# A post-norm decoder layer: two chained layer norms computed from one pass of statistics, with their places on the engines changed

### Which function is being tuned?

```python
def _layernorm(x, axis=-1, eps=1e-05):
    m = jnp.mean(x, axis=axis, keepdims=True)
    v = jnp.var(x, axis=axis, keepdims=True)
    return (x - m) / jnp.sqrt(v + eps)

# in the last attention (_L0_ffn_ref), n = t // e_cnt rows for each e
xn = _layernorm(xe, norm_w, norm_b)     # (x - mu) * rsqrt(var + EPS) * w + b
m = d // 2 ** e
xm = xn[..., :m]                        # q, k, v = xm @ {q,k,v}_w[:, :m].T + bias
...
outs.append(out + x[:, sl, :])          # x itself, not its norm, in the residual

x = _layernorm(x + _L0_attn_ref(x, w_qkv, w_out))         # stages P and A, then X1
x = _layernorm(x + _L0_xattn_ref(x, ctx, ctx, ..., 1))    # stage B: Y2, then X2
x = _layernorm(x + _L0_ffn_ref(x, ...))                   # stages C1 and C: Y3, then OUT
```

### Which lines change?

X2 has, per token, a mean of zero and the variance `v / (v + eps)`, where `v` is the variance of Y2. So `1/sqrt` for both norms together is `((1 + eps) v + eps^2) ^ -0.5`, and Z2 is made from Y2 directly. The second pass of statistics is gone, one power on 4 columns takes the place of two on 2 columns, and the factor 0.25 under the first root makes ScalarE write twice X2 (`X2x2`), so that the sum for Y3 is one addition. On ScalarE, Z2 now stands behind both halves of the exponentials of `PT3`, and X2x2 behind the sixth exponential of `PT1`. On TensorE, `Z` stands behind `scores(0, 2)`. On VectorE, `spread_max` stands ahead of Y2.

```diff
@@ -110,7 +110,7 @@
 
         mask_last = CST[:, CONST_COLS["band"][0]:CONST_COLS["causal"][1]]
         ones32 = sb("ones32", [P, 32])
-        minus_half = sb("minus_half", [P, 2])
+        minus_half = sb("minus_half", [P, 4])
 
 
         XT = sb("XT", [P, 2, S])
@@ -138,7 +138,7 @@
         nmax2, bias2 = sb("nmax2", [P, 2]), sb("bias2", [P, 2])
         sum2, rsum2 = sb("sum2", [P, 2]), sb("rsum2", [P, 2])
         P2, PT2 = sb("P2", [P, 3, P]), sb("PT2", [P, 3, P])
-        Y2, X2, Z2 = sb("Y2", [P, 2, D]), sb("X2", [P, 2, D]), sb("Z2", [P, 2, D])
+        Y2, X2x2, Z2 = sb("Y2", [P, 2, D]), sb("X2x2", [P, 2, D]), sb("Z2", [P, 2, D])
 
         XN = sb("XN", [P, 2, S])
         Q3, K3 = sb("Q3", [P, 2, S]), sb("K3", [P, 2, S])
@@ -191,16 +191,16 @@
 
         low1, y3_ready, select1, x1b_ready = (
             sem(n) for n in ("low1", "y3_ready", "select1", "x1b_ready"))
-        rstd_ready = [sem(f"rstd_ready{i}") for i in range(4)]
+        rstd_ready = {i: sem(f"rstd_ready{i}") for i in (0, 1, 3)}
 
         evac1, max1, msplit1, mcopy1, norm1, ln1 = (
             sem(n) for n in ("evac1", "max1", "msplit1", "mcopy1", "norm1", "ln1"))
-        rec2, max2, ln2, ln2b = sem("rec2"), sem("max2"), sem("ln2"), sem("ln2b")
+        rec2, max2, ln2 = sem("rec2"), sem("max2"), sem("ln2")
         max3, msplit3, mcopy3, norm3, ln3 = (
             sem(n) for n in ("max3", "msplit3", "mcopy3", "norm3", "ln3"))
 
 
-        N_EV1, N_QK3, N_ACT2, N_LN1, N_LN2, N_LN2B, N_LN3 = 2, 4, 7, 8, 8, 6, 10
+        N_EV1, N_QK3, N_ACT2, N_LN1, N_LN2, N_LN3 = 2, 4, 7, 8, 9, 10
         N_SC1, N_SC3, N_T1, N_T3 = 12, 5, 12, 6
         N_NORM1, N_SEL1 = 8, 8
 
@@ -393,13 +393,15 @@
                                         parts[:, i, 1, :, :].rearrange("p m t -> p (m t)"),
                                         ALU.subtract).then_inc(low, 1)
 
-            def root(i, ready, n, seq):
+            def root(i, ready, n, seq, norms=1):
 
                 pool.wait_ge(ready, n)
-                nc.gpsimd.tensor_tensor(rstd[:, i, :], vare[:, i, :], minus_half[:], ALU.pow)\
+                nc.gpsimd.tensor_tensor(rstd[:, i:i + norms, :], vare[:, i:i + norms, :],
+                                        minus_half[:, 0:2 * norms].rearrange("p (n q) -> p n q", q=2), ALU.pow)\
                     .then_inc(rstd_ready[i], 1)
                 pool.wait_ge(rstd_ready[i], 2 * seq + 1)
-                nc.gpsimd.tensor_tensor(shift[:, i, :], nmean[:, i, :], rstd[:, i, :], ALU.mult)\
+                nc.gpsimd.tensor_tensor(shift[:, i:i + norms, :], rstd[:, i:i + norms, :],
+                                        nmean[:, i:i + 1, :].broadcast_to([P, norms, 2]), ALU.mult)\
                     .then_inc(rstd_ready[i], 1)
 
             def run(t, odd):
@@ -418,8 +420,7 @@
                     for i in range(2):
                         low_part(rest1, parts1, mid1, low1, i, 2 * p + i + 1)
                 if on("B", t):
-                    root(1, ln2, N_LN2 * b + N_LN2, b)
-                    root(2, ln2b, N_LN2B * b + N_LN2B, b)
+                    root(1, ln2, N_LN2 * b + N_LN2, b, norms=2)
                 for g in range(4):
                     for block in range(2):
                         if on("A", t):
@@ -431,9 +432,7 @@
                     pool.wait_ge(x2_ready, 2 * c1 + 2)
                     if on("C", t):
                         pool.wait_ge(out_ready, 2 * c + 2)
-                    nc.gpsimd.tensor_tensor(Y3[:], X2[:], B3o[:], ALU.add).then_inc(y3_ready, 1)
-                    pool.wait_ge(y3_ready, 2 * c1 + 1)
-                    nc.gpsimd.tensor_tensor(Y3[:], Y3[:], X2[:], ALU.add).then_inc(y3_ready, 1)
+                    nc.gpsimd.tensor_tensor(Y3[:], X2x2[:], B3o[:], ALU.add).then_inc(y3_ready, 1)
 
             steps(pool, run)
 
@@ -447,9 +446,9 @@
                 nc.scalar.activation(parts[:, i, 1, :, :].rearrange("p m t -> p (m t)"), rest[:, i, :],
                                      ACT.Copy).then_inc(mid, 1)
 
-            def norm_end(i, y, dst, seq, ready):
-
-                act.wait_ge(rstd_ready[i], 2 * seq + 2)
+            def norm_end(i, y, dst, seq, ready, root=None):
+
+                act.wait_ge(rstd_ready[i if root is None else root], 2 * seq + 2)
                 for q in range(2):
                     nc.scalar.activation(dst[:, q, :], y[:, q, :], ACT.Identity, bias=shift[:, i, q:q + 1],
                                          scale=rstd[:, i, q:q + 1]).then_inc(ready, 1)
@@ -521,8 +520,8 @@
                                              scale=1.0 / 16.0).then_inc(exp3, 1)
                     if on("P", t) and k == 0:
                         copy_V1(t, odd)
-                    if on("B", t) and k == 0:
-                        norm_end(1, Y2, X2, b, x2_ready)
+                    if on("B", t) and k == 1:
+                        norm_end(2, Y2, Z2, b, z2_ready, root=1)
                 for j in range(N_T1):
                     if on("A", t):
                         act.wait_ge(scoresT1, N_T1 * a + j + 1)
@@ -531,8 +530,8 @@
                         nc.scalar.activation(PT1[:, j // 3, j % 3, :], BANKS[COL_BANKS1[j % 3]], ACT.Exp,
                                              scale=0.25).then_inc(exp1, 1)
 
-                    if on("B", t) and j == 1:
-                        norm_end(2, X2, Z2, b, z2_ready)
+                    if on("B", t) and j == 5:
+                        norm_end(1, Y2, X2x2, b, x2_ready)
                 if on("C1", t):
                     c1 = t - LAG["C1"]
                     for i in range(2):
@@ -581,6 +580,15 @@
             def norm_moments(i, s, n):
                 dve.wait_ge(s, n + 4)
                 nc.vector.tensor_scalar(vare[:, i, :], mv[:, i, :, 1], EPS, None, ALU.add).then_inc(s, 1)
+                nc.vector.tensor_scalar(nmean[:, i, :], mv[:, i, :, 0], -1.0, None, ALU.mult).then_inc(s, 1)
+
+            def norm_moments_twice(i, s, n):
+
+
+                dve.wait_ge(s, n + 4)
+                var = mv[:, i, :, 1]
+                nc.vector.tensor_scalar(vare[:, i, :], var, EPS, 0.25, ALU.add, ALU.mult).then_inc(s, 1)
+                nc.vector.tensor_scalar(vare[:, i + 1, :], var, 1.0 + EPS, EPS * EPS, ALU.mult, ALU.add).then_inc(s, 1)
                 nc.vector.tensor_scalar(nmean[:, i, :], mv[:, i, :, 0], -1.0, None, ALU.mult).then_inc(s, 1)
 
             def norm(i, y, s, base, n):
@@ -726,23 +734,24 @@
                     copy_max3(c)
                 if on("P", t):
                     rest1_of(t, 1, "Pk")
+                if on("A", t):
+                    spread_max(mrow1, Q1[MROW:P, 1 - odd, :, :], H1, mcopy1, 2 * a + 1)
                 if on("B", t):
                     dve.wait_ge(act2, N_ACT2 * b + 7)
                     nc.vector.reciprocal(rsum2[:], sum2[:]).then_inc(rec2, 1)
                     dve.wait_ge(rec2, b + 1)
                     dve.wait_ge(attn2, 2 * b + 2)
                     dve.wait_ge(x1b_ready, b + 1)
+                    wait(dve, z2_ready, 2 * b)
+                    wait(dve, x2_ready, 2 * b)
                     for q in range(2):
                         nc.vector.scalar_tensor_tensor(out=Y2[:, q, :], in0=bank_of("Y2")[:, q * D:q * D + D],
                                                        scalar=rsum2[:, q:q + 1], in1=X1b[:, q, :],
                                                        op0=ALU.mult, op1=ALU.add).then_inc(ln2, 1)
                     dve.wait_ge(ln2, N_LN2 * b + 2)
-                    norm(1, Y2, ln2, N_LN2 * b, 2)
-                if on("A", t):
-                    spread_max(mrow1, Q1[MROW:P, 1 - odd, :, :], H1, mcopy1, 2 * a + 1)
-                if on("B", t):
-                    dve.wait_ge(x2_ready, 2 * b + 2)
-                    norm(2, X2, ln2b, N_LN2B * b, 0)
+                    norm_stats(1, Y2, ln2)
+                    norm_aggregate(1, ln2, N_LN2 * b + 2)
+                    norm_moments_twice(1, ln2, N_LN2 * b + 2)
                 if on("C", t):
                     divide3(c)
                 if on("C1", t):
@@ -753,7 +762,7 @@
                                                 ALU.mult, ALU.add).then_inc(xn_ready, 1)
                 if on("C", t):
                     dve.wait_ge(attn3, c + 1)
-                    dve.wait_ge(y3_ready, 2 * c + 2)
+                    dve.wait_ge(y3_ready, c + 1)
                     for r0, r1, tile, f0, f1 in NESTED_OUT:
                         nc.vector.tensor_tensor(Y3[r0:r1, tile, f0:f1], bank_of("C4")[r0:r1, tile * D + f0:tile * D + f1],
                                                 Y3[r0:r1, tile, f0:f1], ALU.add).then_inc(ln3, 1)
@@ -1154,10 +1163,10 @@
                 if on("C", t):
                     C3_products(t, 1)
                 scores(0, 2)
+                if on("C1", t):
+                    Z(t)
                 scores(1, 0)
                 scores(1, 1)
-                if on("C1", t):
-                    Z(t)
                 scores(1, 2)
                 scores(2, 0)
```

### Where does the old version spend its time?

One profiled execution on the slowest core, in us unless ns is written; L12 is line 12 of the kernel. 1 busy time (PEld: TensorE's weight loads), 2 busy tenths in 40 slices (PEclk: granted clock), 3 DMA queues, 4 the chain that ended last, 5 costly groups with the idle time before them and its releaser, 6 DMA issues.

```text
span 771.3 us, 18137 instructions
## 1 busy us (share of the span) xinstructions
PE 672.1 (87%) x6177; PEld 491.7 (64%) x6192; DVE 505.5 (66%) x1898; ACT 351.1 (46%) x753; POOL 294.0 (38%) x492
## 2 busy tenths in 40 slices
PE   4385699899999999999999999999999898978764
PEld 3154567676767676676767676677767676756543
DVE  3254548686767776686877677676868676865442
ACT  2041444646463644446463646445463646445311
POOL 3041243435343352434353443435343534425020
PEclk9597989999999999999999999999999999999875
DMA  6954644528191726446281917264362818100000
GB/s 176 185 83 56 109 57 85 86 69 105 52 128 42 108 42 109 69 80 84 73 104 42 127 51 107 44 106 72 77 86 69 112 42 124 42 2 15 2 14 14
DMA packets 94510, 58.82 MB, mean 76 GB/s; under 512 B 5296, under 2 KB 89968, under 8 KB 94448
## 3 DMA queue, kind: packets, MB, share of 16 engines
q1 hardware_dynamic: 94448, 58.09, 44.1%
HBM read 41.30 MB, written 16.78 MB: 75 GB/s over the span
## 4 chain that ended last, share of the span: by engine, by line
PE 69%; DVE 12%; issue 7%; ACT 4%; POOL 4%; DMA 2%; SPq 1%; ACTq 0%; DVEq 0%; POOLq 0%
PE misc L783 10%; PE acc L783 7%; PE misc L789 5%; PE acc L1036 4%; PE col_ps L1008 4%; PE acc L983 4%; PE misc L1059 4%; PE row_ps L850 3%; PE row_ps L783 3%; POOL rstd L399 3%; PE row_ps L866 2%; DVE stats L572 2%; PE misc L915 2%; PE row_ps L845 2%; DVE rsum L681 2%
## 5 line engine op out<-in xcount | busy, mean ns | idle before, releaser
L399 POOL TENSOR_TENSOR rstd<-vare,minus_half 128x2 f32<-128x2 f32 x64 | 60.1, 940 | 163.4 <-DVE nmean L584 163.4
L392 POOL TENSOR_TENSOR parts<-rest,parts 128x512 bf16<-128x512 f32 x32 | 39.0, 1218 | 177.5 <-ACT parts L447 177.5
L648 DVE CUSTOM_DVE_ANT_0 unused<-row_ps,CST 128x256 f32<-128x256 f32 x256 | 92.6, 420 | 7.8 <-issue 7.5
L384 POOL TENSOR_SCALAR_AFFINE_SELECT PT<-PT 128x512 f32<-128x512 f32 x128 | 82.1, 641 | 0.0
L531 ACT ACTIVATE PT<-col_ps 128x512 f32<-128x512 f32 x128 | 69.7, 599 | 18.2 <-PE col_ps L1010 18.1
L783 PE MATMUL acc<-XT,W 128*128 128x256 f32 x256 | 72.3, 401 | 5.2 <-DMA XT<-in_xT 5.2
L638 DVE TENSOR_REDUCE nmax<-row_ps 128x4 f32<-128x512 f32 x64 | 43.4, 678 | 42.1 <-PE row_ps L845 32.5
L1008 PE MATMUL col_ps<-Q,K 128*128 128x256 bf16 x256 | 48.6, 282 | 23.7 <-ACT PT L517 13.0
L783 PEld LDWEIGHTS acc<-XT,W 128*128 128x128 f32 x256 | 47.5, 200 | 15.0 <-DMA W<-in_w_qkvT 5.1
L681 DVE RECIPROCAL rsum<-acc 128x128 f32<-128x128 f32 (+1 forms) x64 | 36.9, 615 | 27.5 <-PE acc L983 27.5
L850 PE MATMUL row_ps<-K,Q 96*128 96x256 bf16 x256 | 50.2, 279 | 0.6 <-DVE nmax L638 0.2
(11 more groups left out here) (145 smaller groups left out, 1790.2 us busy)
## 6 DMA issues: line engine op xcount, KB each, us to landing
parts_dram<-parts SPq DMA_DIRECT2D x32, 384.0 KB, 4.2
Q<-parts_dram SPq DMA_DIRECT2D x96, 128.0 KB, 4.7
K<-parts_dram SPq DMA_DIRECT2D x96, 128.0 KB, 4.8
XT<-in_xT SPq DMA_DIRECT2D x16, 256.0 KB, 5.9
XR<-in_x SPq DMA_DIRECT2D x16, 256.0 KB, 2.8
CT<-in_ctxT SPq DMA_DIRECT2D x16, 256.0 KB, 3.2
out<-OUT SPq DMA_DIRECT2D x16, 256.0 KB, 2.0
W<-in_w_qkvT SPq DMA_DIRECT2D x1, 512.0 KB, 3.5
```

Source lines behind the costliest of these rows:

```text
L384: nc.gpsimd.affine_select(p, p, [[0, 4], [1, P]], ALU.is_ge, fill_zero, base=0, channel_multiplier=-1).then_inc(select1, 1)
L392: nc.gpsimd.tensor_tensor(parts[:, i, 2, :, :].rearrange("p m t -> p (m t)"), rest[:, i, :], parts[:, i, 1, :, :].rearrange("p m t -> p (m ...
L399: nc.gpsimd.tensor_tensor(rstd[:, i, :], vare[:, i, :], minus_half[:], ALU.pow)\
L648: last = nc.vector.tensor_tensor_reduce(unused[:, h, :], row_ps[:, j % 2, u * S:u * S + S], mask_last[:], -1.0, 3.0e38, ALU.add, ALU.min, ...
```

### How fast was the old version?

| | |
|---|---|
| median of 3 runs | 773.23 us (771.97 to 776.46) |
| profiled execution | 772.98 us, its span 771.3 us |
| mean granted TensorE clock | 0.947 |
| busy: TensorE matmul | 672.1 us (87%) |
| busy: VectorE | 505.5 us (66%) |
| busy: ScalarE | 351.1 us (46%) |
| busy: GpSimd | 294.0 us (38%) |
| chain that ended last | PE 69%; DVE 12%; issue 7%; ACT 4%; POOL 4%; DMA 2% |

### Faster or slower?

Faster: a run takes 3.1% less time than it did.

The changed kernel takes 750.07 us, median of 4 runs (745.92 to 753.63), against 772.6 us for the kernel before, median of 4 (771.95 to 776.46; three of these four are the runs of the median of 773.23 us given above). The ratio is 0.969, with a 95% interval of 0.9653 to 0.9726: 22.5 us by the two medians, about 24 by the ratio. The profiled execution is the longest of the four, 753.63 us at a mean granted clock of 0.948; the other three had 0.953 to 0.961.

A forecast was written before the change was run, and what follows sets the result against it. The prediction took TensorE's fixed order, broken where it waits for others, as the bound: 1.2 us in each of 15 steps, 18 us, plus about 1 us near the end, giving 754 us, 749 to 762 in 8 of 10 cases.

The forecast's parts named there:

- TensorE's stand ahead of the scores would go: At the first PT1 scores: TensorE's idle 1.29 us there vanishes, with TensorE going from products to scores without a stop.
- Z2 would end about 1.4 us behind the start of the scores: On ScalarE in a steady step: Z2 ends before TensorE wants it behind the third group of scores.
- the removed work matters only through the chain: VectorE's second statistics, for which it waited 2.2 us, fall away; the sum counts no separate gain for them.
- 1.2 us in each of 15 steps, because XN would hold part back: Steps with both stages: output product of the last attention 1.1 to 1.3 us sooner, waiting for XN's last piece; 18 us.
- Nothing counted for step 2: Step 2, first with stage B: the sum had no term for it and gave no reason.
- About 1 us more near the end: The step near the end in which nothing covers the chain from Y2 to Z: about 1 us gained.
- The way it might have ended slower: Root on four columns over 3 us, Z2 holding back the first PT1 exponentials: about 780 us; chance of slower 0.02.

### Why was the prediction right about the mechanism and wrong about the size?

**The main cause.** Two parts of the change remove TensorE's stand together, and neither does alone. In each steady step of the kernel before, TensorE stood 1.29 us ahead of the first scores of PT1, since ScalarE made X2 ahead of the second half of the last attention's exponentials, and X2 had to wait for the root. With ScalarE's norm work behind both halves the stand is gone, and since Z2 is formed from Y2, with one root, Z2 is in time behind them. The four combinations were measured: old place, Z2 from X2, 772.6 us; new place, Z2 from X2, 773.8 us, where TensorE stands 1.54 us at Z instead; old place, Z2 from Y2 (and the copy into Q ahead of Y2, as in the change), 779.8 us, with a stand of 1.88 us; new place, Z2 from Y2, 750.07 us, with neither. The new places of `Z` on TensorE and of twice X2 on ScalarE were not tried apart.

**That TensorE's stand ahead of the scores would go: right.** The waits of the kernel before have it ten times for 13.0 us, those of the kernel after not once. The ten are the steps of the loop; outside it the same stand is there with no releaser named, 1.4 us in steps 3, 14 and 15 and 0.57 in step 16. Together that is 17.7 us in 14 steps. That Z2 would end about 1.4 us behind the start of the scores was right too: it ended 1.56 us behind it, and TensorE came to it 2.20 us behind it.

**That the removed work matters only through the chain: right, and shown.** With the second statistics, a second power and product and a second addition done again for results that nobody reads, the kernel took 751.01 us. That put 18.8 us of work back on VectorE and 33.1 on GpSimd, which had lost 17.6 and 39.1, and it left steps 3 to 16 at 578.45 us for 578.38.

**1.2 us in each of 15 steps, because XN would hold part back: a little low per step, and a step too many.** XN follows the division, the division follows TensorE's products, and all moved together. TensorE stands 0.38 us for XN at the output product now, but that product still starts 6.31 us behind the scores, as before. Steps without a turn of the loop went from 41.91 to 40.55 us, which is 1.36 us and all of the stand. Steps with a turn, every other one in the loop, gave only 0.8 to 1.3 us. At the turn in step 10 VectorE stands with no releaser named, 2.48 us before and 2.81 after, and TensorE stands for VectorE's maximum behind it, 1.02 us before and 1.34 after, so 0.32 us are given back; why VectorE's stand grew, no run tells. Steps 3 to 15 gave 16.60 us and step 16, whose stand was the short one, gave 0.23: 16.8 for the 18 that were counted, at a mean granted clock of 1.00 in both kernels. Step 17, the fifteenth that was counted, has no first attention, so there is no such stand in it to remove.

**Nothing counted for step 2: this is the step of the prediction that failed.** The sum had no term for it and gave no reason. Step 2 has the cross attention and no last attention to fill TensorE, so the chain from Y2 to Z2 holds TensorE up there, and the change shortens that chain. It went from 52.36 to 47.30 us, 5.06 us. Before, TensorE stood there three times, 2.34 us for the copy into Q, 1.39 us for an exponential that was behind X2 and 1.57 us for Z2, 5.30 us; after, once, 3.13 us:

```profile
91.47 0.39 PE L1008 MATMUL col_ps<-Q,K 128*128 128x256 bf16 x2 [2.34 <-DVE Q L633]
93.92 0.61 PE L1008 MATMUL col_ps<-Q,K 128*128 128x256 bf16 x2 [1.39 <-ACT PT L531]
96.95 1.12 PE L797 MATMUL misc<-CST,Z 128*128 128x128 f32 x4 [1.57 <-ACT Z L454]
```

The whole step, in the kernel before and then in the kernel after:

```profile
56.19:108.55 52.36, 37.41 (x245) 26.41 (x243) 24.17 (x94) 17.71 (x36) 16.20 (x27) 0.80 0.57 88
56.48:103.78 47.30, 34.52 (x244) 24.70 (x242) 23.11 (x88) 17.05 (x36) 13.66 (x24) 0.89 0.63 98
```

The stands are 2.17 us shorter. The mean granted clock rose from 0.80 to 0.89, and TensorE was busy 2.89 us less with the same matmuls; the two make up the 5.06. Which of the parts of the change it was, the other kernels tell. With two passes on the way to Z2 and only X2 moved, step 2 took 52.59 us. With one pass it took 48.95 us with Z2 at the old place, 48.12 us with the copy into Q put back behind the norm, and 48.98 us with the removed work done again beside the chain. So 3.4 us or more of it go with the single pass (where `Z` also stands sooner on TensorE, which was not tried apart), and the place of the copy is not its cause. The prediction had named the chain "in which nothing covers it" only for the step near the end.

**About 1 us more near the end: not settled by this pair.** In step 17 the last attention covers the chain after all: its division, and not Z2, is what XN waits for, and TensorE's stand for Z2 was only 0.65 us there before and is none after. From the end of step 16 on the profiled execution of the kernel after took 69.74 us for 67.54. The granted clock goes with that: over the stretch from the last attention's scores to its output product the kernel after had 0.62 and took 13.77 us, the kernel before 0.78 and 12.06 us. The kernel with the removed work done again, whose orders are those of the change, had 0.97 there and took 10.47 us. The stretches of the three, the kernel after first, the kernel before next, then the one with the work done again:

```profile
702.28:716.05 13.77, 8.77 (x117) 6.79 (x117) 6.24 (x22) 4.13 (x10) 1.22 (x2) 0.62 0.00 1
```

```profile
724.03:736.09 12.06, 6.54 (x118) 4.89 (x117) 7.40 (x28) 4.25 (x10) 1.78 (x4) 0.78 0.01 1
```

```profile
704.69:715.16 10.47, 5.30 (x118) 4.24 (x117) 7.37 (x29) 4.13 (x10) 2.07 (x4) 0.97 0.01 2
```

For the same matmuls TensorE was busy 8.77, 6.54 and 5.30 us. By these means, of its two levels, 2.4 and 1.2 GHz, the clock was at 2.4 nearly throughout the third stretch and mostly at 1.2 in the first. The Trainium skill, TensorE: Matmul & The Clock Gate, section "What's actually happening", says that the window over which the chip judges TensorE's activity runs free of the kernel. By that rule the same code can meet the end at either clock. The three rows agree with it; they do not show that it is the cause.

**The total.** The forecast was 754 us, 19 less than the 773.23 of the kernel before; measured are 750.07 us and a ratio of 0.969, which is 22 to 24 less. The profiled execution, at 753.63 us, is near the forecast by luck, by errors that cancel: 5 us too few for step 2, 1 us too many for the steps from 3 on, and 3 us too many for the end. The other three executions took 745.92 to 750.89 us at clocks of 0.961 to 0.953. That their shorter times lie at the end of the program is likely, as the end alone spans 64.9 to 69.7 us between executions with the same orders, but they have no trace: the pair with traces differs by 19.35 us, and where the further 3 us of the medians lie stays open.

**The way it might have ended slower,** a root on four columns of over 3 us, did not come: it took 1.02 us.

### What carries over to other kernels?

Work in front of a shared engine's urgent instruction costs by where it stands and what it waits for, not by its length: look for the bank that the busiest engine stands at, and move what delays its release behind it. Then ask what hangs on the moved work, since a chain of two passes only carries the stand to its own end; here it took an algebraic step, one pass for both norms, to make the move pay. Count the first and last steps of a pipeline apart from the steady ones: with fewer stages on, a chain that others cover in the middle can be the bound, as it was in step 2, and that one step gave nearly as much as four steady ones (5.06 us for 1.36 each).

### What did the hardware show beside that?

- A GpSimd instruction that runs beside VectorE's copy into Q (1.22 us, bf16, SBUF to SBUF) can take longer by most of that copy. The power on 4 columns took 1.02 us alone and 2.05 us beside the copy, that on 2 columns 0.69 and 1.73 us, and the subtraction for the low part 1.16 us alone and 1.53 us where the copy covered its start. The Trainium skill, Advanced Engine Details and Errata, section "VectorE Performance Modes", says that VectorE's second SBUF port is shared with GpSimd and that GpSimd's instructions and those of VectorE that use both ports block each other. The rows agree, though none shows which ports the copy used. In these kernels it costs nothing: 751.19 us with the root beside the copy.
- Twice the columns made the power longer by a half, 0.69 to 1.02 us, so one power on 4 columns is cheaper than two on 2 (1.38 us).
- The mean granted clock differs from run to run by over a hundredth, and the time with it: 753.63 us at 0.948, 750.89 at 0.953, 749.25 at 0.957, 745.92 at 0.961, for one and the same kernel.
